# Four graph layers on one core: the order of steps with and without messages in layers 2 and 3

## The chip, the core and the metric

One core of a Trainium2 chip. The metric is the device time of one launch in microseconds (us). The kernel before: median 3794.36 us of two runs (3790.74 and 3797.99).

## The reference

20000 nodes with 256 features, 5000 edges sorted by target. Four graph layers follow one another, each added to its input and normalised by row. The change touches the last two, here cut to their core:

```python
# layer 2: three hops of mean aggregation; layer 3: three hops with degree weights and self loops
h = x @ W_in + b_in
for l in range(3):
    agg = segment_sum(h[src], dst) / max(deg, 1)
    h = relu(agg @ W_agg[l] + h @ W_self[l] + b_hid[l])
x = layernorm(x + h @ W_out + b_out)

h = x
for W, b in ((W1, b1), (W2, b2), (W3, b3)):      # 256 -> 512 -> 512 -> 256
    h = relu(segment_sum((h @ W)[src] * norm, dst) + own_weight * (h @ W) + b)
x = layernorm(x + h)
```

## The kernel before, in words

Nodes that no edge touches are done densely first (to about 1600 us). The 10000 rows that stand for the edges' ends, 5000 for one end and 5000 for the other, go through layers 0 and 1 (`layers01`) and then through layers 2 and 3 (`layers23`, from about 2250 us to the end). `layers23` works in steps of C = 500 rows (four groups of R = 125). A step is written (layer, hop, half, n): three hops, two halves of 5000 rows, ten steps n in each half. In layer 2 the rows of half 1 get messages, in layer 3 those of half 0; the other half of each hop has none. This text calls a step with messages M and one without F, and writes (2,1) for hop 1 of layer 2. An M step of a hop reads rows of both halves of the hop before; an F step reads only its own 500 rows, which the step of the same half and n wrote one hop earlier.

The order is written out by hand in `steps` (L1650): in each hop all F, then all M; between the layers four empty places (`PAUSE`). Each engine runs through the same list in one loop over k, and touches several neighbours of k in a fixed order:

- SP, place k: loads the own rows of step k+3 from the table of the hop before (`s_line`), after step k has left the same one of three buffers `ow`; writes back the own rows that were gathered for k+1 (only hops (2,0) and (3,0): `gathered`, `s_swap`); loads the residual rows of k+1 in (2,2) and (3,2).
- POOL, place k: gathers for step k+3, by four indirect DMAs for own rows in (2,0) and (3,0) and four for messages (three buffers `ms`, counted by messages); before the messages it waits in `hop_stored` until the hop before is in memory. Then, in this order, the addition of `b_out` to the residual of k (2,2), the root of the variance of step k-1 (2,2), or the four scatters of step k-1 into the output and the root of step k (3,2).
- PE, place k: transposes of the messages of k+1, transposes of the own rows of k+1 (in M steps of (3,1) behind the products of k: `late`), the products of k, the second products of k-1 (W_out in (2,2), W3 in (3,1)). Eight banks of PSUM go round in the order of use.
- ACT, place k: scales own rows of k+2 (layer 3), copies transposed own rows of k+1 out of PSUM, normalises step k-2 of (2,2), applies relu to k-1 and stores it, evacuates the products of k in (2,2) and (3,1), copies and stores the second products of k-1 in (3,1), normalises k-1 in (3,2).
- DVE, place k: weighs the messages of k+2 (L2096), makes the running sums of k+1 (L2109 to L2114), adds them to the own rows where both share a weight (`with_own`, L2124), evacuates the products of k, and makes the sums and statistics of k-1 in (2,2) and of k in (3,2).

Every engine is in order: what stands behind a wait in this list waits too. The lines of the profile's rows: L1871 gathers, L1868 the copy of indices ahead of them, L1880 the end of the root, L1921 scatters, L1937 transposes of own rows, L1949 of messages, L1969 products of (2,0) and (2,1), L55 first products of (2,2) and (3,1), L1986 products of (3,0), L2014 second products.

Of the kernel before, what the change touches and what calls it, by code (L numbers as in the profile page):

```python
# [13 lines left out]
P = 128  # L14
R = 125
J = 4
# [1628 lines left out]
def layers23(nc, K, A, S):  # L1645
# [9 lines left out]
    hop = 2 * half  # L1655

    def there(k):
# [62 lines left out]
    LAST = 4  # L1720
    scattered = on_slot(lambda k: kind(k) == (3, 2), LAST, 16 * J)

# [31 lines left out]
    with ExitStack() as ctx:  # L1754
        sb, ps, sem = scopes(nc, ctx, "l23")
        seg = [sb(f"seg{i}", [P, K["E"] + 1], BF16) for i in range(2)]
        ow, ms = ([sb(f"{n}{i}", [R, J * 2 * D]) for i in range(3)] for n in ("ow", "ms"))
# [28 lines left out]

        ends = t + [y[i][:, 0:J * D].rearrange("p (j d) -> p j d", j=J) for i in range(2)]

        def end_rows(k):
            return ends[k % LAST] if kind(k) == (3, 2) else t[k % 2]  # L1790

        def mean_read(e, k):
            if k in norms and kind(k) == (2, 2):
                e.wait_ge(s_x3, ntail[k])
            elif k in norms:
                e.wait_ge(s_out, nlast[k])

        def bank(use):
# [30 lines left out]
        @block.sync  # L1829
        def _(e):  # L1830
            for i in range(2):
                e.dma_start(seg[i][:], S["seg16"][i:i + 1, :].broadcast_to([P, K["E"] + 1])).then_inc(s_seg, 16)
            e.dma_start(bias1[:], A["L2_gnn_b_hid"][1].unsqueeze(0).broadcast_to([R, D])).then_inc(s_bias, 16)
            e.dma_start(biasG[:], A["L3_gnn_b1"].unsqueeze(0).broadcast_to([R, 2 * D])).then_inc(s_bias, 16)
            for k in range(-3, END + 3):
                n = k + 3
                if there(n) and not gathered(n):
                    if there(k):
                        if scaled(k) and turned(k) and gathered(k):
                            e.wait_ge(s_self, nscaled[k])  # L1840
                        elif turned(k):
                            e.wait_ge(s_To, nturned[k])
                        else:
                            e.wait_ge(s_own, nlast[k])
                        if gathered(k):
                            e.wait_ge(s_swap[k % 3], swapped[k])
                    e.wait_ge(s_st[(n - hop) % 2], stored[n - hop])
                    src = {(2, 1): S["H"][1], (2, 2): S["H"][2], (3, 1): S["G"], (3, 2): S["Z"]}[kind(n)]
                    move(e, rows(ow[n % 3], n), rows_of(src, row(n)), s_line[n % 3])
                n = k + 1  # L1850
                if there(n) and gathered(n):
                    e.wait_ge(s_fetch[n % 3], fetched[n])
                    move(e, rows_of(S["X2s"] if kind(n) == (2, 0) else S["X3s"], row(n)), rows(ow[n % 3], n),
                         s_swap[n % 3])
                if there(n) and kind(n) in ((2, 2), (3, 2)):
                    if there(n - 2) and kind(n - 2) == (2, 2):
                        e.wait_ge(s_sum, ntail[n - 2])
                    elif there(n - 2) and kind(n - 2) == (3, 2):
                        e.wait_ge(s_t, nlast[n - 2])
                    e.wait_ge(s_swap[(n - 2 * hop) % 3], swapped[n - 2 * hop])  # L1860
                    move(e, res[n % 2], rows_of(S["X2s"] if kind(n) == (2, 2) else S["X3s"], row(n)), s_res[n % 2])
            for i in range(LAST):
                e.wait_ge(s_sc[i], hop * 16 * J // LAST)

        @block.gpsimd
        def _(e):
# [6 lines left out]
            def root(n):  # L1873
                mean_read(e, n - 2)
                ln_pool(e, K, L[n % 2], norms[n])
                e.wait_ge(L[n % 2]["s_rstd"], norms[n])
                e.tensor_tensor(nm[n % 2][:, :], L[n % 2]["mv"][:, :, 0], L[n % 2]["rstd"][:, :], ALU.mult)\
                    .then_inc(s_mr[n % 2], 1)
                e.wait_ge(s_mr[n % 2], norms[n])
                e.tensor_scalar(nm[n % 2][:, :], nm[n % 2][:, :], -1.0, None, ALU.mult).then_inc(s_nm[n % 2], 1)  # L1880

            for k in range(-3, END + 2):
# [14 lines left out]
                if there(n) and msg(n):  # L1897
                    q = nmsg[n] - 1
                    if q >= 3:
                        e.wait_ge(s_Tm, q - 2)  # L1900
                    if n >= hop:
                        hop_stored(e, n)
# [10 lines left out]
                if there(n) and kind(n) == (3, 2):  # L1913
                    if n - LAST in scattered:
                        e.wait_ge(s_sc[n % LAST], scattered[n - LAST])
                    e.tensor_copy(ir[n % LAST][:], K["nodeU"][:, steps[n][2], steps[n][3] * J:(steps[n][3] + 1) * J])\
                        .then_inc(s_ir[n % LAST], 1)
                    e.wait_ge(s_ir[n % LAST], scattered[n] // (16 * J))
                    e.wait_ge(s_out, nlast[n])
                    for j in range(J):  # L1920
                        e.indirect_dma_start(A["out"], bass.IndirectOffsetOnAxis(ap=ir[n % LAST][:, j:j + 1], axis=0),  # L1921
                                             end_rows(n)[:, j, :], None).then_inc(s_sc[n % LAST], 16)
                if there(k) and kind(k) == (3, 2):
# [96 lines left out]
        def _(e):  # L2020
# [7 lines left out]
            def own_T(n):  # L2028
                e.wait_ge(s_To, nturned[n])
                if there(n - 2) and mains(n - 2):  # L2030
                    e.wait_ge(s_M, nmain[n - 2])
                for b in range(blocks(n)):
                    e.activation(owT[n % 2][:, b, :], bank((n, "o", b))[:, 0:C], ACT.Copy).then_inc(s_ea, 1)  # L2033

            for k in range(-2, END + 3):
                n = k + 2
                if there(n) and scaled(n):
                    own_there(e, n)
                    if gathered(n):
                        if nscaled[n] > 2:  # L2040
                            e.wait_ge(s_To, nturned[k])
                        else:
                            e.wait_ge(s_st3[n % 2], stored3[3 * hop - 2 + n % 2])
                        out = t[n % 2]
# [21 lines left out]
                if there(k) and kind(k) in ((2, 2), (3, 1)):  # L2066
                    bias, f = (K["b_hid2"], hT[k % 2]) if kind(k) == (2, 2) else (K["b2"], hT[k % 2])
                    if there(k - 2) and seconds(k - 2):
                        e.wait_ge(s_c, 2 * nsecond[k - 2])
# [4 lines left out]
                if there(n) and kind(n) == (3, 1):  # L2074
                    if n - 2 in stored:
                        e.wait_ge(s_st[n % 2], stored[n - 2])
                    for b in range(2):
# [9 lines left out]
        def _(e):  # L2087
# [10 lines left out]
            def sums(n):  # L2098
# [6 lines left out]
                e.wait_ge(s_Tm, q + 1)  # L2105
                if q >= 2 and there(n - 2) and msg(n - 2):
                    e.wait_ge(s_M, nmain[n - 2])
                for b in range(nb):
# [9 lines left out]
            def with_own(n):  # L2118
                e.wait_ge(s_ag, nmsg[n])
                e.wait_ge(s_To, nturned[n])  # L2120
                if there(n - 2):
                    e.wait_ge(s_M, nmain[n - 2])
                for b in range(blocks(n)):
# [3 lines left out]
            def main_out(k):  # L2127
                if k - 2 in stored and kind(k) != (3, 2):
                    e.wait_ge(s_st[k % 2], stored[k - 2])
                for b in range(mains(k)):  # L2130
# [21 lines left out]
            for k in range(-2, END + 3):  # L2152
# [12 lines left out]
                if there(k) and kind(k) == (3, 2):  # L2165
                    e.drain()
                    if k - LAST in scattered:
                        e.wait_ge(s_sc[k % LAST], scattered[k - LAST])
                    elif k % LAST >= 2:
                        e.wait_ge(s_st[k % 2], max(stored[c] for c in stored if c % 2 == k % 2))  # L2170
                    if msg(k):
# [12 lines left out]
                    e.wait_ge(s_t, nlast[k])  # L2184
                    mean_read(e, k - 2)
                    ln_stats(e, L[k % 2], norms[k], end_rows(k))
                n = k - 1
                if there(n) and kind(n) == (2, 2):
                    e.wait_ge(s_x2b, ntail[n])
                    if n - 2 in stored3:  # L2190
                        e.wait_ge(s_st3[n % 2], stored3[n - 2])
                    for b in range(2):
# [3 lines left out]
                    e.drain().then_inc(s_sum, 1)  # L2196
                    mean_read(e, n - 2)
                    ln_stats(e, L[n % 2], norms[n], t[n % 2])
# [63 lines left out]
```

## Time and profile before

| | before |
|---|---|
| runs, median (lowest to highest) | 3794.36 us (3790.74 to 3797.99) |
| the profiled execution | 3800.27 us, of it 3798.1 us span |
| busy PE, DVE, ACT, POOL | 77%, 55%, 24%, 53% |
| mean granted clock of PE | 0.852 |
| DMA | 323.59 MB, mean 85 GB/s |

The span reaches from the first to the last instruction. "Busy" is time in which an instruction of the engine runs. The granted clock is a share of 2.4 GHz. A wait is put down to what released it.

### The profile page before, as it was taken

The page shows a single profiled execution, that of the slowest core. Times are in us where ns is not written, and L with a number is a line of the kernel's source. Part 1 is how long each engine was busy: PE and PEld are TensorE (multiplying, and loading weights), DVE is VectorE, ACT ScalarE, POOL GpSimd, SP SyncE. Part 2 cuts the span into 40 slices and gives each one's busy share as a digit, 9 for nine tenths or more (in the row PEclk, how much of TensorE's full clock was granted, in tenths as well). Part 3 has the DMA queues.
Part 4 walks back from the last instruction along what each step waited for, and adds up shares of the span by engine and source line. Part 5 has one row for each costly group of instructions (what it writes and reads, how often), then busy time and mean ns, then how long its engine had stood idle before and what let it go on. Part 6 is the DMA issues. An engine that isn't in the chain of part 4 may idle for free. (4 is left out here: it accounts for less than half of the span.)

```text
span 3798.1 us, 37685 instructions
## 1 busy us (share of the span) xinstructions
PE 2911.2 (77%) x11677; PEld 1990.5 (52%) x11677; DVE 2075.2 (55%) x4927; ACT 901.2 (24%) x1497; POOL 1997.0 (53%) x2034
## 2 busy tenths in 40 slices
PE   2765799999999858855396857899978799999021
PEld 2444466666555536645285635687644356666021
DVE  3886666666667313588625953564544610344364
ACT  0100222222222212322231112134323232322221
POOL 0511677777776357645681248663867710120686
PEclk7988899999999978877575558999989899999555
DMA  3000011111110023222440237576748752342443
GB/s 122 12 1 12 17 23 22 22 22 22 22 22 17 12 62 77 74 55 71 113 116 25 71 113 196 151 217 169 174 119 238 198 139 68 101 109 67 130 120 91
DMA packets 303165, 323.59 MB, mean 85 GB/s; under 512 B 99697, under 2 KB 254360, under 8 KB 302378
## 3 DMA queue, kind: packets, MB, share of 16 engines
q0 software_dynamic: 117120, 115.20, 13.0%
q1 hardware_dynamic: 111832, 124.56, 12.2%
q10 hardware_dynamic: 74060, 81.94, 7.4%
q8 instruction: 77, 1.26, 0.1%
q14 instruction: 76, 0.62, 0.1%
HBM read 197.20 MB, written 123.30 MB: 84 GB/s over the span
## 5 line engine op out<-in xcount | busy, mean ns | idle before, releaser
L2109 DVE TENSOR_TENSOR_SCAN l_agg<-l_seg,l_carry,l_ring 128x500 f32<-128x500 bf16 x140 | 167.0, 1240 | 203.7 <-PE l_ring L1949 196.4
L55 PE MATMUL l_ring<-l_owT,k_W 128*128 128x500 f32 x640 | 271.6, 582 | 0.0
L304 PE MATMUL dense_ring<-dense_g,k_W 128*128 128x500 f32 x640 | 271.5, 582 | 0.0
L1949 PE MATMUL l_ring<-k_ident,l_ms 125*128 125x125 f32 x560 | 86.3, 306 | 233.9 <-DVE l_ms L2096 208.8
L1871 POOL DMA_INDIRECT l_ow<-X,l_io x160 | 198.9, 1243 | 49.7 <-issue 35.6
L1949 PEld LDWEIGHTS l_ring<-k_ident,l_ms 125*128 125x128 f32 x560 | 72.2, 159 | 253.6 <-DVE l_ms L2096 217.2
L304 PEld LDWEIGHTS dense_ring<-dense_g,k_W 128*128 128x128 f32 x640 | 121.6, 190 | 139.0 <-issue 138.0
L55 PEld LDWEIGHTS l_ring<-l_owT,k_W 128*128 128x128 f32 x640 | 120.1, 190 | 137.5 <-issue 137.3
L370 ACT ACTIVATE dense_g<-dense_ring,k_b 128x500 f32<-128x500 f32 x160 | 108.2, 676 | 345.1 <-PE dense_ring L304 345.1
L1937 PE MATMUL l_ring<-k_ident,l_ow 125*128 125x125 f32 x880 | 118.9, 283 | 79.5 <-DMA l_ow<-X,l_io 73.3
L2033 ACT ACTIVATE l_owT<-l_ring 128x500 f32<-128x500 f32 x180 | 94.8, 586 | 356.8 <-PE l_ring L1937 354.7
L1969 PE MATMUL l_ring<-k_Wself,l_owT 128*125 128x256 f32 x640 | 168.7, 405 | 11.6 <-ACT l_owT L2033 8.3
L1868 POOL COPY l_ix<-k_m1s 125x4 uint32<-125x4 uint32 x20 | 3.7, 187 | 304.8 <-PE l_ring L1949 262.6
L1937 PEld LDWEIGHTS l_ring<-k_ident,l_ow 125*128 125x128 f32 x880 | 104.6, 148 | 100.8 <-DMA l_ow<-X,l_io 77.2
L1986 PE MATMUL l_ring<-k_W,l_owT 128*125 128x512 f32 x320 | 151.3, 628 | 0.2
L304 PE MATMUL dense_ring<-dense_h,k_Wself 128*128 128x500 f32 x320 | 149.8, 592 | 0.9 <-ACT dense_h L370 0.9
L304 PE MATMUL dense_ring<-dense_x3T,k_W 128*128 128x500 f32 x320 | 148.9, 590 | 0.1
L65 PE MATMUL dense_pA<-k_W,dense_g 128*125 128x256 f32 x640 | 143.4, 382 | 1.5 <-ACT dense_g L370 1.5
L1969 PEld LDWEIGHTS l_ring<-k_Wself,l_owT 128*125 128x125 f32 x640 | 125.6, 202 | 32.8 <-ACT l_owT L2033 13.8
L2014 PE MATMUL l_ring<-k_W,l_hT 128*125 128x256 f32 x640 | 141.3, 379 | 0.0
L1456 ACT ACTIVATE l_y<-l_y,l_nm,l_nB_rstd 125x256 f32<-125x256 f32 x160 | 82.9, 589 | 219.2 <-POOL l_nm L1242 219.2
L2096 DVE TENSOR_TENSOR l_ms<-l_ms,k_norm 125x1024 f32<-125x1024 f32 (+1 forms) x30 | 47.3, 1577 | 159.7 <-DMA l_ms<-Z,l_ix 73.1
(440 smaller groups left out, 7305.9 us busy)
## 6 DMA issues: line engine op xcount, KB each, us to landing
X<-l_y ACTq DMA_DIRECT2D x40, 448.0 KB
H<-l_y ACTq DMA_DIRECT2D x40, 448.0 KB
l_ow<-H SPq DMA_DIRECT2D x40, 448.0 KB
G<-l_y ACTq DMA_DIRECT2D x20, 896.0 KB
l_ow<-G SPq DMA_DIRECT2D x20, 896.0 KB
l_own<-X SPq DMA_DIRECT2D x20, 448.0 KB
X2s<-l_ow SPq DMA_DIRECT2D x20, 448.0 KB
l_res<-X2s SPq DMA_DIRECT2D x20, 448.0 KB
```

Of the source, the lines that this page charges most:

```text
L55: mm = e.matmul(out, w[:, k, m * P:(m + 1) * P], xT[:, k, :], start=first and k == 0, stop=last and k == blocks - 1)
L65: mm = e.matmul(out[0:R, j, :], xT[:, k, j * R:(j + 1) * R], w[:, k, :], start=k == 0, stop=k == blocks - 1)
L304: mm = e.matmul(ring[:, slot[n], 0:C], wt[:, k, m * P:(m + 1) * P], xin[:, k, :], start=k == 0, stop=k == nb - 1)
L370: e.activation(out[:, m, :], ring[:, slot[n], 0:C], f, bias=bias[:, m:m + 1]).then_inc(s_ev, 1)
L1871: e.indirect_dma_start(buf[:, j, :], None, tab, bass.IndirectOffsetOnAxis(ap=ib[:, j:j + 1], axis=0)).then_inc(s_row, 16)
L1937: mm = e.transpose(bank((n, "o", b))[:, j * R:(j + 1) * R], src[:, j, b * P:(b + 1) * P], K["ident"][0:R, 0:R])
L1949: mm = e.transpose(bank((n, "m", b))[:, j * R:(j + 1) * R], rows(ms[q % 3], n)[:, j, b * P:(b + 1) * P], K["ident"][0:R, 0:R])
L1969: mm = e.matmul(tiles((k, "M", j // 2))[:, j % 2, :], x[:, b, j * R:(j + 1) * R], w[:, b, :], start=a == 0 and b == 0, stop=a == len(terms ...
L1986: mm = e.matmul(bank((k, "M", j))[0:R, :], xT[:, b, j * R:(j + 1) * R], K["W1"][:, b, :], start=b == 0, stop=b == DB - 1)
L2014: mm = e.matmul(tiles((n, "c", j // 2))[:, j % 2, :], hT[n % 2][:, b, j * R:(j + 1) * R], w[:, b, :], start=b == 0, stop=b == nb - 1)
L2033: e.activation(owT[n % 2][:, b, :], bank((n, "o", b))[:, 0:C], ACT.Copy).then_inc(s_ea, 1)
L2109: e.tensor_tensor_scan(a[:, b, :], sg[:, c * C:(c + 1) * C], bank((n, "m", b))[:, 0:C], carry[:, b:b + 1], ALU.mult, ALU.add).then_inc(s_e ...
```

## The change

`steps` is put together in another way. The first hop's F steps of a layer stay ahead. Then the M steps of hops 0 and 1 are woven with the F steps of the hop behind: after each second M comes one F, and what is left of the F stands behind the last M. At the end of each layer come the M steps of hop 2. So each layer runs F(0); M M F M M F M M F M M F M M F F F F F F with M of hop 0 and F of hop 1; the same with M of hop 1 and F of hop 2; M(2). The pause between the layers stays.

Since neighbours in the list are now of different hops, waits that named step k-2 or the step 20 places back look up the step meant (`last`, `hop_ago`, `products_read`, `y_free`, and `hop_stored` by kind). Buffers by step number (`ow`, `y`, `t`, `owT`, `hT`) go on by step number. The four buffers of the last rows are counted by (3,2) steps, and two of them lie in the flags of layer 2 (`wide_seg`) instead of `y`, which (3,1) steps still use.

```diff
-    steps = [(2, l, h, n) for l in range(3) for h in (0, 1) for n in range(half)]
-    PAUSE = 4
-    steps += [None] * PAUSE
-    steps += [(3, l, h, n) for l in range(3) for h in (1, 0) for n in range(half)]
+    PAUSE, BETWEEN = 4, half // 2
+
+    def part(layer, l, h):
+        return [(layer, l, h, n) for n in range(half)]
+
+    def woven(busy, free):
+        out = []
+        for i, step in enumerate(busy):
+            out.append(step)
+            out += free[i * BETWEEN // half:(i + 1) * BETWEEN // half]
+        return out + free[BETWEEN:]
+
+    steps = []
+    for layer, h in ((2, 1), (3, 0)):
+        steps += [None] * PAUSE if steps else []
+        steps += part(layer, 0, 1 - h)
+        steps += woven(part(layer, 0, h), part(layer, 1, 1 - h))
+        steps += woven(part(layer, 1, h), part(layer, 2, 1 - h))
+        steps += part(layer, 2, h)
...
+    def last(k, there_is, ring=2):
+
+        return next((c for c in range(k - ring, -1, -ring) if there(c) and there_is(c)), None)
...
+    def end_slot(k):
+        return (nlast[k] - 1) % LAST
+
+    def hop_ago(k):
+        layer, l, h, n = steps[k]
+        return at[layer, l - 1, h, n]
...
-        ends = t + [y[i][:, 0:J * D].rearrange("p (j d) -> p j d", j=J) for i in range(2)]
+        wide_seg = seg[1][0:R, 0:4 * J * D].bitcast(F32).rearrange("p (i j d) -> p i j d", i=2, j=J)
+        ends = t + [wide_seg[:, i, :, :] for i in range(2)]
...
+        def y_free(e, n):
+            k = last(n, lambda c: c in stored)
+            if k is not None:
+                e.wait_ge(s_st[k % 2], stored[k])
+
+        def products_read(e, k):
+            if k >= 0 and nmain[k]:
+                e.wait_ge(s_M, nmain[k])
...
         def hop_stored(e, k):
-            before_it = [c for c in range(k) if there(c) and kind(c) != kind(k)]
-            for c in before_it[-2:]:
-                if kind(c) == (2, 2):
-                    e.wait_ge(s_st3[c % 2], stored3[c])
-                else:
-                    e.wait_ge(s_st[c % 2], stored[c])
+            made = {(2, 1): (2, 0), (2, 2): (2, 1), (3, 0): (2, 2), (3, 1): (3, 0), (3, 2): (3, 1)}[kind(k)]
+            s_made, table = (s_st3, stored3) if made == (2, 2) else (s_st, stored)
+            for i in range(2):
+                e.wait_ge(s_made[i], max(table[c] for c in range(END) if there(c) and kind(c) == made and c % 2 == i))
...
-                    e.wait_ge(s_st[(n - hop) % 2], stored[n - hop])
+                    e.wait_ge(s_st[hop_ago(n) % 2], stored[hop_ago(n)])
...
-                    if n - LAST in scattered:
-                        e.wait_ge(s_sc[n % LAST], scattered[n - LAST])
+                    i = end_slot(n)
+                    if nlast[n] > LAST:
+                        e.wait_ge(s_sc[i], scattered[n] - 16 * J)
...
-                if there(n - 2):
-                    e.wait_ge(s_M, nmain[n - 2])
+                products_read(e, n - 2)
```

## Rows read from the trace of the kernel before

**Rows 1.** Busy time by stage: (2,0) M, (2,1) M, (3,0) M, (3,2) from its gathers; columns in line one.

```profile
core 0: us, PE busy (x) PEld busy (x) DVE busy (x) ACT busy (x) POOL busy (x), PEclk, DMA share, GB/s
2328.20:2461.10 132.90, 101.86 (x458) 82.22 (x458) 74.94 (x101) 21.11 (x30) 94.38 (x84) 0.87 0.59 153
2510.00:2593.20 83.20, 82.10 (x458) 72.87 (x457) 63.41 (x71) 20.22 (x30) 46.29 (x35) 1.00 0.66 178
2906.90:3047.90 141.00, 105.42 (x314) 53.95 (x313) 86.36 (x112) 34.86 (x47) 97.42 (x87) 0.85 0.75 200
3583.00:3798.10 215.10, 39.98 (x160) 33.13 (x160) 113.75 (x191) 45.99 (x96) 164.62 (x173) 0.50 0.43 106
```

**Rows 2.** Chain that ended last, an F of (3,1), and its last F: start, us, what.

```profile
3095.52 13.42 PE l_ring L55 x32
3108.94 6.91 PE l_ring L2014 x32
3115.84 1.71 PE l_ring L1937 x16
...
3249.75 13.42 PE l_ring L55 x32
```

**Rows 3.** Timeline of POOL in (3,2): start, us, engine, line, operation, [idle before].

```profile
3517.30 1.32 POOL L1921 DMA_INDIRECT out_dram<-l_t,l_ir  x1 [24.48 <-ACT l_t L2024]
...
3528.86 1.32 POOL L1921 DMA_INDIRECT out_dram<-l_t,l_ir  x1 [2.89 <-ACT l_t L2024]
...
3582.97 0.18 POOL L1868 COPY l_ix<-k_m1s 125x4 uint32<-125x4 uint32 x1
```

**Rows 4.** Timeline where (2,0) passes into (2,1) and on: PE and POOL.

```profile
2468.82 1.02 PE L1937 MATMUL l_ring<-k_ident,l_ow 125*128 125x125 f32 x8
...
2473.13 1.02 PE L1937 MATMUL l_ring<-k_ident,l_ow 125*128 125x125 f32 x8
...
2476.23 0.19 POOL L1868 COPY l_ix<-k_m2d 125x4 uint32<-125x4 uint32 x1 [33.05 <-DMA H<-l_y]
...
2517.29 1.10 PE L1969 MATMUL l_ring<-k_Wself,l_owT 128*125 128x256 f32 x4 [1.10 <-ACT l_owT L2033]
```

**Rows 5.** Timeline of PE in (3,0), the first two M steps.

```profile
2905.99 1.07 PE L1949 MATMUL l_ring<-k_ident,l_ms 125*128 125x125 f32 x8 [0.70 <-DVE l_ms L2096]
...
2907.75 7.03 PE L1986 MATMUL l_ring<-k_W,l_owT 128*125 128x512 f32 x16
...
2925.42 1.90 PE L1937 MATMUL l_ring<-k_ident,l_t 125*128 125x125 f32 x8 [1.25 <-DVE l_owT L2124]
2927.11 8.53 PE L1986 MATMUL l_ring<-k_W,l_owT 128*125 128x512 f32 x16
```

**Rows 6.** Timeline where (2,2) passes from F to M: PE, POOL, DVE.

```profile
2647.75 3.62 PE L2014 MATMUL l_ring<-k_W_out,l_hT 128*125 128x256 f32 x16
...
2656.17 0.19 POOL L1868 COPY l_ix<-k_m2d 125x4 uint32<-125x4 uint32 x1
...
2661.54 1.21 POOL L1871 DMA_INDIRECT l_ms<-H,l_ix  x1 [0.30 <-issue]
...
2669.27 1.23 DVE L2096 TENSOR_TENSOR l_ms<-l_ms,k_inv 125x1024 f32<-125x1024 f32 x1 [7.48 <-DMA l_ms<-H,l_ix]
...
2670.55 1.82 PE L1949 MATMUL l_ring<-k_ident,l_ms 125*128 125x125 f32 x8 [3.85 <-DVE l_ms L2096]
...
2680.89 1.22 DVE L2096 TENSOR_TENSOR l_ms<-l_ms,k_inv 125x1024 f32<-125x1024 f32 x1 [7.17 <-DMA l_ms<-H,l_ix]
...
2684.97 1.20 DVE L2114 SCALAR_TENSOR_TENSOR l_agg<-l_seg,l_agg 128x1000 f32<-128x1000 bf16 x1
```

**Rows 7.** POOL's gathers in the M steps of (2,1) (from 2510 to 2570).

```profile
DMA to landing us min/median/max: 4.0/5.0/6.6
```

**Rows 8.** POOL's first twelve gathers for (2,1) (from 2476 to 2497).

```profile
DMA to landing us min/median/max: 5.7/6.8/7.4
```

**Rows 9.** Timeline in the M steps of (3,1): own transposes, then DVE's addition.

```profile
3334.24 1.87 PE L1937 MATMUL l_ring<-k_ident,l_ow 125*128 125x125 f32 x16
...
3336.21 2.43 DVE L2124 TENSOR_TENSOR l_owT<-l_ring,l_agg 128x500 f32<-128x500 f32 x4 [7.91 <-PE l_ring L1937]
```

More of the change, by code:

```diff
@@ L1649, in layers23 @@
     half = K["E"] // C
-    steps = [(2, l, h, n) for l in range(3) for h in (0, 1) for n in range(half)]
-    PAUSE = 4
-    steps += [None] * PAUSE
-    steps += [(3, l, h, n) for l in range(3) for h in (1, 0) for n in range(half)]
+    PAUSE, BETWEEN = 4, half // 2
[14 more added lines that the diff above has]
+        steps += part(layer, 2, h)
     END = len(steps)
     hop = 2 * half
+    at = {step: k for k, step in enumerate(steps) if step is not None}
     def there(k):
@@ L1720, in layers23, with normed_kind, in_t @@
     LAST = 4
-    scattered = on_slot(lambda k: kind(k) == (3, 2), LAST, 16 * J)
+    scattered = {k: 16 * J * ((nlast[k] - 1) // LAST + 1) for k in range(END) if there(k) and kind(k) == (3, 2)}
+    msg_at = [k for k in range(END) if there(k) and msg(k)]
+    def last(k, there_is, ring=2):
+        return next((c for c in range(k - ring, -1, -ring) if there(c) and there_is(c)), None)
+    def normed_kind(k):
+        return kind(k) in ((2, 2), (3, 2))
+    def in_t(k):
+        return kind(k) == (2, 2) or (scaled(k) and gathered(k))
+    def end_slot(k):
[3 more added lines that the diff above has]
+        return at[layer, l - 1, h, n]
     def pe_uses(k):
@@ L1855, in _ @@
                 if there(n) and kind(n) in ((2, 2), (3, 2)):
[L1856 to L1860, printed above, removed]
+                    c = last(n, normed_kind)
+                    if c is not None and kind(c) == (2, 2):
+                        e.wait_ge(s_sum, ntail[c])
+                    elif c is not None:
+                        e.wait_ge(s_t, nlast[c])
+                    c = hop_ago(hop_ago(n))
+                    e.wait_ge(s_swap[c % 3], swapped[c])
                     move(e, res[n % 2], rows_of(S["X2s"] if kind(n) == (2, 2) else S["X3s"], row(n)), s_res[n % 2])
@@ L1900, in _ @@
                         e.wait_ge(s_Tm, q - 2)
-                    if n >= hop:
+                    if kind(n) != (2, 0):
                         hop_stored(e, n)
@@ L2039, in _ @@
                     if gathered(n):
-                        if nscaled[n] > 2:
-                            e.wait_ge(s_To, nturned[k])
+                        c = last(n, in_t)
+                        if kind(c) == (2, 2):
+                            e.wait_ge(s_st3[c % 2], stored3[c])
                         else:
-                            e.wait_ge(s_st3[n % 2], stored3[3 * hop - 2 + n % 2])
+                            e.wait_ge(s_To, nturned[c])
                         out = t[n % 2]
@@ L2067, in _ @@
                     bias, f = (K["b_hid2"], hT[k % 2]) if kind(k) == (2, 2) else (K["b2"], hT[k % 2])
-                    if there(k - 2) and seconds(k - 2):
+                    if k >= 2 and nsecond[k - 2]:
                         e.wait_ge(s_c, 2 * nsecond[k - 2])
@@ L2074, in _ @@
                 if there(n) and kind(n) == (3, 1):
[L2075 to L2076 removed]
+                    y_free(e, n)
                     for b in range(2):
@@ L2105, in sums @@
                 e.wait_ge(s_Tm, q + 1)
-                if q >= 2 and there(n - 2) and msg(n - 2):
-                    e.wait_ge(s_M, nmain[n - 2])
+                if q >= 2:
+                    products_read(e, msg_at[q - 2])
                 for b in range(nb):
@@ L2127, in main_out @@
             def main_out(k):
-                if k - 2 in stored and kind(k) != (3, 2):
-                    e.wait_ge(s_st[k % 2], stored[k - 2])
+                if kind(k) != (3, 2):
+                    y_free(e, k)
                 for b in range(mains(k)):
@@ L2166, in _ @@
                     e.drain()
[L2167 to L2170, printed above, removed]
+                    if nlast[k] > LAST:
+                        e.wait_ge(s_sc[end_slot(k)], scattered[k] - 16 * J)
+                    elif end_slot(k) < 2:
+                        e.wait_ge(s_To, nturned[max(c for c in range(END) if there(c) and in_t(c))])
                     if msg(k):
```

37 lines of the change are left out of this document (19 added, 18 removed).

## The prediction, made before the changed kernel ran

> **What bounds the kernel now.** I read the page first: its slices show a TensorE (PE) that is nearly full until about 3510 us and then almost idle. The change touches layers 2 and 3 alone (about 2250 us to the end), so I cut that stretch into its stages [rows 1]. F is a step without messages, M one with messages; ten of each make a hop.
>
> The stages have different limits. The M steps of hop (2,0) take 132.9 us, 13.3 us each; POOL issues eight gathers in each (own rows and messages). The M steps of (2,1) take 83.2 us, and PE is busy for 82.1 of them. The M steps of (3,0) take 141.0 us, 14.1 us each, again eight gathers, and PE is busy 105.4 us at a mean granted clock of 0.85. After that the chain that ended last is PE alone [rows 2]: an F step of (3,1) is 13.42 + 6.91 + 1.71 = 22.04 us of PE, and the first products of the last F start at 3249.75.
>
> After PE's end comes (3,2), which has almost nothing for PE (clock 0.50, the lower level, 1.2 of 2.4 GHz [rows 1]). Its F steps follow each other every 11.56 us, from scatter to scatter [rows 3]: four scatters, the root of the variance on POOL, the normalisation on ACT, for which POOL's next scatter waits. Ten F steps stand behind the last product; from the seventh on POOL also gathers (first at 3582.97). From there 14 rounds take 215.1 us [rows 1]: four without gathers, so ten of (215.1 - 46.2) / 10 = 16.9 us. So PE idles while POOL and the DMAs work, and POOL idles while PE works.
>
> **The change part by part.** The new list runs, for the first two hops of each layer, M0 M1 F0 M2 M3 F1 M4 M5 F2 M6 M7 F3 M8 M9 F4 F5 to F9, where F belongs to the next hop. F4 follows the last M, so four F steps are covered and six stand behind. No step's instructions change. A moved F takes along its line load and, in (2,2) and (3,2), its residual load on SP; its transposes and products on PE; its evacuations on ACT and DVE; its store on ACT's queue, and in (2,2) and (3,2) its root on POOL; in (3,2) also four scatters.
>
> *(3,2), F under the M steps of (3,1).* An M there is 23.75 us of PE (an F's 22.04 and 1.71 of message transposes), and POOL has four gathers in it. In a pair's 47 us F's scatters and root (11.56 us with ACT's part) fit. Behind PE's end remain F4 to F9 and the M steps. ACT is in order, F4's normalisation stands behind the copies of the last Z rows, so F4 starts where F0 starts now. Four rounds go: 4 x 11.56 = 46 us. The first gathers wait until all Z rows are stored. POOL reaches them two rounds (23 us) after its first scatter; from the last product (2468.8) to POOL's release by a store (2476.23) it is 7.4 us in (2,0) [rows 4], so nothing is added; without the cover it would be those 7 us. Term -46 us, bounds -46 to -39.
>
> *(3,1), F under the M steps of (3,0).* An M costs PE two groups of eight transposes (1.76 us by the starts, 2905.99 to 2907.75) and 6.9 us of products [rows 5], 8.6 us. A group F M M is 22.0 + 17.2 = 39.2 us of PE, against 2 x 14.1 = 28.2 us of POOL and DMA: PE becomes the limit, and its waits are filled. M1's own transposes start at 2925.42 [rows 5]; they take 1.7 us, M0's products 8.5 (slow clock), F0's transposes 1.7, M1's products 6.9: 2944.2. Four groups, 156.8 us: 3101.0. F5's transposes 1.7: F4's products start at 3102.7, F9's 13.4 + 1.7 + 4 x 22.04 = 103.3 us later, at 3206.0, against 3249.75 now [rows 2]. That is 43.8 us; I take 43. If gathers and F didn't overlap at all, the gain would be 0. Bounds -45 to 0. POOL has 11 us of slack a group, so somewhat slower gathers cost nothing.
>
> *(2,2), F under the M steps of (2,1).* This one loses. A round of POOL is gathers, addition for the residual, root of the step before. An F's root needs its second product and DVE's statistics, and the gathers of the M five places on stand behind it. [Rows 6] show the chain once today, where (2,2) passes from F to M: an F's second product ends at 2651.4, POOL turns to the gathers behind the root at 2656.17, issues the last at 2661.54, DVE has it at 2669.27 (7.7 us), PE has idled 3.85 us. DVE weighs the new messages before it makes the sums of the M before, and needs 5.3 us for both (2680.89 to 2686.17). Woven, the chain runs from F0, F1 and F2 to M5, M7 and M9: 10.2 us to the last issue, 5.5 landing (median 5.0 in this hop [rows 7], 7.7 above), 5.3 of DVE, 21.0 us. PE's own work in that time is an F's transposes, an M's products, four groups of transposes of the next two M's, and an F's first products. An F of (2,1) takes 4.31 us (2468.82 to 2473.13 [rows 4]): 0.86 of transposes and 3.45 of products, as many as an F's first here; an M has twice as many products, 6.9. So 0.86 + 6.9 + 4 x 0.86 + 3.45 = 14.6 us. Stall 6.4 us, three times. PE restarts slowly: after its 3.85 us eight transposes took 1.82 us [rows 6] against 1.02 to 1.07 [rows 4, 5], so 0.8 us more each. Term 3 x 7.2 = +22. Bounds: 0 if the root comes early, +32 with 7.7 us of landing and 1.5 of slow clock.
>
> *(2,1), F under the M steps of (2,0).* A pair takes POOL 26.6 us, a group PE 2 x 8.6 + 4.3 = 21.5 us: F is covered. Behind the last M POOL is released at 2476.23 [rows 4]. The second M's last message gather is issued 11.6 us later (twice the 5.4 us of [rows 6] and one gather), lands after 6.8 us [rows 8], then 5.3 us of DVE: the first M's products can start at 2499.9, and six F steps at 4.3 us fit before. Now they start at 2517.29 [rows 4]: -17 us. One price is new: the own rows have three buffers by step number, and every third is now an F's, so gathers wait for the M two before, no longer three. Eight gathers 12.2 us, landing 4 to 7, weighing 1.2, transposes 1.8 make 19 to 22 us, and up to 6.9 more where PE is inside another M, against 26.6. Behind that wait on POOL stand the messages of the same M, for which DVE and then PE wait. I take 0.75 us a group, 3 us. Term -14, bounds -17 to -5.
>
> *The M steps of (3,1) themselves.* DVE's addition of the sums (2.43 us, 0.26 us behind the own transposes) hides today under the 6.9 us of second products of the step before [rows 2, 9]. The second M of a pair now follows an F of (3,2), which has none. PE waits 2.7 us, four times; with 0.8 us for the clock 14 us. Bounds 0 to +20.
>
> The clock's 0.8 us at these seven waits is 5.6 us of the sum. The Trainium skill, page "TensorE: Matmul & The Clock Gate", section "Loop structure matters more than you think", speaks against weaving of this kind: waits for data between matmuls let the clock fall to its lower level. The trace agrees for the wait of 3.85 us and shows none of 2.7 us; by the rule all seven pay, as summed, and if the four short ones didn't, the sum would be 3.2 us better.
>
> The rest costs nothing: the buffers for the last rows move to flags of layer 2 that layer 3 doesn't read, and the rewritten waits name the same events.
>
> Sum: -46 - 43 + 22 - 14 + 14 = -67 us. The profiled execution took 3800.27 us (span 3798.1), so 3733 on its scale; the median of the runs, 3794.36, is 5.9 lower and gives **3727 us**.
>
> **Rivals.**
> - *The small waits do not appear* (0.20). If POOL's chain in (2,1) stays hidden, -89 us, 3705; if DVE's addition does too, 3691. For it: landings reach down to 4.0 us in that hop [rows 7]. Against: even then 15.5 + 4.0 = 19.5 us exceed 14.6.
> - *The woven (3,0) doesn't run at PE's pace* (0.16). ACT in its order has the scaling of own rows, the stores of G and F's evacuations; SP moves F's loads between the write-backs of own rows. Half of the gain lost: 3748; all: 3770. For it: 0.75 of the DMA time is taken in that stage [rows 1], and F adds a load and a store. Against: 11 us of slack a group.
> - *Slower: two buffers for own rows are too few* (0.04). In both gathering hops the chain gather, write-back, buffer free, next gather would set the pace, at POOL's wait before the own gathers. Rows say only that it is under 3 x 13.3 = 40 us now, as three buffers carry that pace; two carry 26.6 us in (2,0) and 39.2 in (3,0). Eight groups: 8.4 us more in each eats the 67 us, and from there on it is slower (3794 and more); 18 us more make it over 2% slower.
> - *The forecast* (0.60), own range 3711 to 3745.
>
> **How the numbers follow.** About 2% (76 us, 3718.5) is what a measurement of this kernel can tell from no change. The forecast lies 8 us short of that line; I put 0.11 of its 0.60 beyond it, and all of the first rival's 0.20: faster 0.31. Slower by over 2% 0.03, the rest, 0.66, within 2%. Range 3702 to 3766: it leaves out the lower end of the first rival and the far ends of the second and third, about 2 in 10. Every bound on one side would give 3686 and 3802.
>
> **What would show it.** Behind PE's end 14 rounds of 16.9 us and less, only two of 11.56 before the first gather, and that gather about 28 us after the end, confirm the 46 us. PE without gaps, at full clock, 39 us a group from M2 of (3,0) on, confirm the 43; gaps before the message transposes refute them. In (2,1) three waits of PE, 4 us on the weighing and 2.4 on the sums, 32 us a group instead of 24.9, confirm the loss; none refute it. In (3,1) four waits of about 3 us on DVE's addition. POOL waiting for the write-back of own rows would show the third rival. I would be wrong most easily on the layer-2 terms, which nearly cancel and rest on one passage each.

## The result, and the profile after

The changed kernel takes 3752.45 us (median of two runs, 3749.31 and 3755.59), against 3794.36: a ratio of 0.989 (95% interval 0.987 to 0.992), about 1% faster. The forecast of 3727 was 25 us too good; its range, 3702 to 3766, holds the time. Measured again beside other kernels, the changed kernel came to 3749.7 us, ratio 0.987 (0.986 to 0.989).

The profiled execution took 3749.31 us (span 3747.5, 3798.1 before). The table cuts both spans at the same events, read from the timelines of PE: the first own transposes of each part, the last products of an F of (3,1), and the last second product ("PE's end").

| stretch | before | after | change | forecast |
|---|---|---|---|---|
| up to the first F of (2,0) | 2259.5 | 2256.3 | -3 | 0 |
| to the first M of (2,1) | 250.5 | 238.2 | -12 | -14 |
| to the first M of (2,2) | 162.2 | 197.0 | **+35** | **+22** |
| to the first M of (3,0) | 234.7 | 242.4 | +8 | 0 |
| to the last products of F of (3,1) | 342.9 | 296.9 | -46 | -43 |
| to PE's end | 263.0 | 278.1 | +15 | +14 |
| to the end of the span | 285.4 | 238.6 | -47 | -46 |
| sum | | | -51 | -67 |

Three gains and one small loss came as summed. The loss in (2,1) was larger than summed. A single row is good to a few us only: in a second profiled execution of the changed kernel (it was measured again, below) the second row is 231.2 us and the sixth 284.6, while the others lie within 2 us of this table. Busy time by stage of the changed kernel (the views of [rows 1]): (2,1) M with its F, (3,0) M with (3,1), (3,1) M, and all behind PE's end.

```profile
core 0: us, PE busy (x) PEld busy (x) DVE busy (x) ACT busy (x) POOL busy (x), PEclk, DMA share, GB/s
...
2494.50:2691.50 197.00, 168.18 (x779) 132.89 (x777) 90.10 (x149) 58.73 (x98) 84.63 (x85) 0.92 0.56 152
...
2933.90:3244.10 310.20, 305.25 (x1082) 178.74 (x1082) 102.68 (x125) 97.96 (x151) 114.37 (x104) 0.98 0.54 153
3244.10:3508.90 264.80, 253.64 (x1009) 165.84 (x1007) 134.37 (x164) 69.40 (x112) 69.93 (x71) 0.99 0.44 117
3508.90:3747.50 238.60, 39.98 (x160) 33.11 (x160) 119.87 (x209) 50.61 (x105) 177.30 (x189) 0.50 0.42 106
```

In (3,0) PE now works 305.25 of 310.20 us at a clock of 0.98; before, it was busy 105.42 of 141.00 in the M steps of (3,0) at 0.85. In the stretch of (2,1) it now idles 29 of 197 us, at a mean clock of 0.92; before, it was busy 82.10 of the 83.20 us of the M steps there, at full clock. The tail, on POOL's timeline of the changed kernel (it answers [rows 3]):

```profile
3513.42 1.31 POOL L1967 DMA_INDIRECT out_dram<-l_t,l_ir  x1 [21.73 <-ACT l_t L2070]
...
3525.24 1.31 POOL L1967 DMA_INDIRECT out_dram<-l_t,l_ir  x1 [2.91 <-ACT l_t L2070]
...
3533.74 1.34 POOL L1916 DMA_INDIRECT l_ms<-Z,l_ix  x1 [0.53 <-POOL l_ix L1913]
```

There are two rounds of scatters before the first gather of Z, six before, and that gather comes 25 us after PE's end.

Two waits of PE are new in their stages. The summaries of PE's waits, first in the woven part of (2,1) (2512 to 2645), then in the M steps of (3,1) (3244 to 3509):

```profile
PE l_ring L1995 <- DVE l_ms L2141: 18.9, 3, 6.6
PE l_ring L2015 <- ACT l_owT L2078: 2.2, 3, 0.8
...
PE l_ring L55 <- DVE l_owT L2168: 11.1, 4, 2.8
```

Columns: who waits for whom, us in total, times, longest. In (2,1) there are three waits for weighed messages, as many as forecast. In (3,1) there are four of 2.79 us for DVE's addition, at 2.7 forecast.

The chain of one of the three waits of (2,1), out of the timelines of PE, POOL and DVE (it answers [rows 6]):

```profile
2570.14 3.62 PE L2060 MATMUL l_ring<-k_W_out,l_hT 128*125 128x256 f32 x16
...
2576.12 0.38 DVE L92 BATCH_NORM_AGGREGATE l_n_mv<-l_n_stats 125x2 f32<-125x6 f32 x4
2576.42 1.19 DVE L2141 TENSOR_TENSOR l_ms<-l_ms,k_inv 125x1024 f32<-125x1024 f32 x1
...
2576.67 1.03 POOL L127 TENSOR_SCALAR l_n_vare<-l_n_mv 125x4 f32<-125x4 f32 x1 [17.53 <-DVE l_n_mv L92]
...
2579.39 0.18 POOL L1913 COPY l_ix<-k_m2d 125x4 uint32<-125x4 uint32 x1
2580.09 1.33 POOL L1916 DMA_INDIRECT l_ms<-H,l_ix  x1 [0.51 <-POOL l_ix L1913]
...
2584.77 1.22 POOL L1916 DMA_INDIRECT l_ms<-H,l_ix  x1 [0.30 <-issue]
...
2591.49 1.23 DVE L2141 TENSOR_TENSOR l_ms<-l_ms,k_inv 125x1024 f32<-125x1024 f32 x1 [9.24 <-DMA l_ms<-H,l_ix]
...
2592.77 1.93 PE L1995 MATMUL l_ring<-k_ident,l_ms 125*128 125x125 f32 x8 [6.19 <-DVE l_ms L2141]
...
2597.08 1.10 PE L2015 MATMUL l_ring<-k_Wself,l_owT 128*125 128x256 f32 x4 [0.72 <-ACT l_owT L2078]
```

An F's second product ends at 2573.76. DVE's statistics are done at 2576.50, POOL's root at 2579.44. Only then do the gathers of the M five places on leave. POOL had stood idle for 17.53 us before the root. PE idles 6.19 us.

### The profile page after: what moved, and what is told of

The parts are those of the page before. It is cut to its first block and busy times, and to the rows that moved or that the text cites. A ratio compares the mean times of both kernels' runs of the same rounds, so it can differ in the third digit from the quotient of the medians.

```text
span 3747.5 us, 37706 instructions
## 1 busy us (share of the span) xinstructions
PE 2907.6 (78%) x11677; PEld 1991.5 (53%) x11677; DVE 2080.1 (56%) x4927; ACT 899.7 (24%) x1497; POOL 2000.3 (53%) x2034
## 5 line engine op out<-in xcount | busy, mean ns | idle before, releaser
L127 POOL TENSOR_SCALAR l_n_vare<-l_n_mv 125x4 f32<-125x4 f32 x40 | 14.9, 372 | 274.8 <-issue 234.3
L2032 PE MATMUL l_ring<-k_W,l_owT 128*125 128x512 f32 x320 | 143.7, 602 | 0.0
L2015 PEld LDWEIGHTS l_ring<-k_Wself,l_owT 128*125 128x125 f32 x640 | 124.0, 199 | 28.8 <-ACT l_owT L2078 10.2
L525 POOL DMA_INDIRECT dense_spb<-list,dense_idxp x80 | 106.0, 1325 | 57.9 <-POOLq L522 37.6
```

Source lines behind the costliest of these rows:

```text
L525: e.indirect_dma_start(spb[:, c:c + 1], None, S["list"], bass.IndirectOffsetOnAxis(ap=idxp[:, c:c + 1], axis=0)).then_inc(s_sp, 16)
L2015: mm = e.matmul(tiles((k, "M", j // 2))[:, j % 2, :], x[:, b, j * R:(j + 1) * R], w[:, b, :], start=a == 0 and b == 0, stop=a == len(terms ...
L2032: mm = e.matmul(bank((k, "M", j))[0:R, :], xT[:, b, j * R:(j + 1) * R], K["W1"][:, b, :], start=b == 0, stop=b == DB - 1)
```

## The experiments

Lengths of a stretch are cut as in the table. Times are medians, ratios those to the kernel before on the same chip; the median of before was 3795.4 to 3797.1 us beside all of them, so the ratios can be set side by side.

**Each weave taken back alone.** Four kernels, each the changed one with one pair of hops as before, here (2,1) with (2,2):

```diff
         for i, step in enumerate(busy):
             out.append(step)
-            out += free[i * BETWEEN // half:(i + 1) * BETWEEN // half]
-        return out + free[BETWEEN:]
+            if busy[0][:2] != (2, 1):
+                out += free[i * BETWEEN // half:(i + 1) * BETWEEN // half]
+        return out + (free[BETWEEN:] if busy[0][:2] != (2, 1) else free)
```

> The changed kernel, with the weave of (2,1) with (2,2) taken back: the ten M of (2,1), then the ten F of (2,2). The other three weaves stand. Theory (the gathers of a later M stand behind the root of an F of (2,2) on POOL, and PE, DVE and POOL wait for each other in a chain): the stretch from the first M of (2,1) to the first M of (2,2), 162.2 us in the kernel before and 197.0 in the changed one, goes back to 162, and the time to 3718 us (3752.45 - 34.8), a ratio to the kernel before of 0.980. By the forecast's own size for that chain (22 us) it is 3730 us, ratio 0.983. Rival (the loss is no matter of this order, the F of (2,2) only cost more wherever they stand): the stretch stays above 185 and the time above 3745 us.

> The changed kernel, with the weave of (2,0) with (2,1) taken back alone. Theory (F of (2,1) in the M steps of (2,0) is covered work): 13 us come back, 3765 us, ratio 0.992; the stretch up to the first M of (2,1) is 12 to 14 us longer. Rival (that gain is only given on to the wait at the next passage, so that it is worth nothing in the sum): 3752 us.

> The changed kernel, with the weave of (3,0) with (3,1) taken back alone. Theory (an F of (3,1) is 9.2 us of PE work that M steps of (3,0) leave room for): 43 to 46 us come back, 3795 to 3798 us, ratio 1.000 to 1.001, and the stretch from the first M of (3,0) to the last products of F of (3,1) goes from 296.9 us to 340-343. Rival (the woven M steps of (3,0) run slower and give part of it back elsewhere): under 3785 us.

> The changed kernel, with the weave of (3,1) with (3,2) taken back alone. Theory (five rounds of scatters on POOL leave the tail, 46 us, and the M steps of (3,1) lose 14 to 15 us to waits for DVE's addition): 31 to 33 us come back, 3784 us, ratio 0.9973; the tail after PE's last product goes from 238.6 to 285 us and the stretch from the last products of F of (3,1) to PE's end from 278 to 263. Rival (the 15 us of that stretch are no waits for the addition but come with the weave of (3,0)): the stretch stays at 275 or more and the time is at 3798 us.

| taken back | median, us | ratio (95%) | its own stretch, changed kernel → this, us | change there, us |
|---|---|---|---|---|
| (2,1) with (2,2) | 3712.0 | 0.979 (0.977-0.982) | first M of (2,1) to first M of (2,2): 197.0 → 165.3 | -32 |
| (2,0) with (2,1) | 3759.9 | 0.991 (0.989-0.992) | first F of (2,0) to first M of (2,1): 238.2 → 251.5 | +13 |
| (3,0) with (3,1) | 3786.3 | 0.997 (0.996-0.999) | first M of (3,0) to first M of (3,1): 310.1 → 353.2 | +43 |
| (3,1) with (3,2) | 3768.9 | 0.994 (0.992-0.995) | first M of (3,1) to the end: 503.4 → 534.3 | +31 |

By stretches the four are as the theory had them. Without the weave of (2,1) the kernel is 38 us faster than the changed one's 3749.7. In that stretch PE is busy again (windows of this kernel):

```profile
2493.90:2659.10 165.20, 157.86 (x778) 126.05 (x777) 90.30 (x149) 58.07 (x98) 90.23 (x85) 0.99 0.68 181
```

For the last pair both halves of the term show. The M steps of (3,1), now without F, take 249.7 us with PE busy throughout, 15 us less, and the tail takes 46 us more:

```profile
3232.00:3481.70 249.70, 249.70 (x1009) 164.33 (x1007) 117.20 (x124) 61.99 (x96) 35.19 (x35) 1.00 0.35 97
3481.70:3766.30 284.60, 40.04 (x161) 33.14 (x160) 136.84 (x249) 59.02 (x121) 206.75 (x225) 0.51 0.44 111
```

So the 15 us belong to that weave, and the rival (they come with (3,0)) falls. The 46 us are four rounds of scatters, six before the first gather of Z against two, and not the five of the expectation. All four medians came out below the expected times, by 5 to 15 us. Those of the last three moved less than their stretches: +10, +37 and +19 us against 3749.7, and not 13, 43 and 31. In the fourth kernel's trace the missing 12 us lie in stretches that no edit touched: (2,0) 3.6 us shorter than in the first trace of the changed kernel, the woven (2,1) 4.7, (3,0) 3.2.

**The changed kernel again**, as the base of the next three.

> The changed kernel once more, beside the next three, as their base. By its two runs, 3752 us, ratio 0.989. The four runs that each took one weave back came out 8 to 14 us under what that base and the stages of the traces give, so if the base was high by that much, 3738 to 3744 us, ratio 0.985 to 0.987.

3749.7 us, ratio 0.987: the base was 3 us high, not 8 to 14, and the rest of the gap between medians and stretches stays open. The woven (2,1) took 197.1 us again. The M steps of (3,1) up to PE's end took 271.2 us here, 264.8 in the first trace, with the same four waits of 2.79 us but a lower clock:

```profile
3238.60:3509.80 271.20, 260.06 (x1009) 168.08 (x1007) 134.33 (x164) 69.40 (x112) 69.75 (x71) 0.96 0.44 114
```

**POOL's order.** All weaves stay; the root of a woven F of (2,2) goes behind the gathers that stood behind it.

```diff
-                n = k - 1
-                if there(n) and kind(n) == (2, 2):
-                    root(n)
+                for n in (k - 2, k - 1):
+                    if there(n) and kind(n) == (2, 2) and (there(n + 1) and kind(n + 1) == (2, 1)) == (n == k - 2):
+                        root(n)
+                n = k - 1
```

> The changed kernel with all its weaves, but in the woven part of (2,1) with (2,2) POOL takes the root of an F of (2,2) one place later, behind the four gathers of the M three places on. Theory (the loss is POOL's order: gathers that stand behind a root): the three stalled groups of M, M and F (34 to 36 us) come to 25, as the first one, the stretch from the first M of (2,1) to the first M of (2,2) falls from 197 to about 165 us, and the time is within 5 us of the one with that weave taken back, 3712 us. Rival (the loss is late landing and slow operations where DVE and POOL work at once): the groups stay above 30 us, and the time at 3735 us or more.

3720.4 us, ratio 0.980 (0.978 to 0.981): 29 us less. That is 8 us above the kernel without this weave, where at most 5 were expected; the two intervals overlap. The intervals between F0, F1, F2, F3 and F4 on PE, 24.9, 36.1, 33.9 and 34.3 us in the changed kernel, are 25.1, 24.9, 24.9 and 24.9. The stretch is 167.4 us. PE has no wait in the woven part (the summary of its waits from 2509 to 2612 has no line), and its clock is back:

```profile
2492.10:2659.50 167.40, 159.82 (x778) 127.41 (x777) 90.12 (x149) 58.37 (x98) 88.79 (x85) 0.98 0.68 179
```

The rival, late landing as the cause, is refuted: here the gathers of (2,1) landed later than in the changed kernel, and nobody waited for them. POOL's gathers here, from 2510 to 2605, and, below, those of the changed kernel from 2535 to 2645 (20 gathers, median 4.7 us):

```profile
DMA to landing us min/median/max: 4.3/6.5/10.8
```

```profile
l_ms<-H,l_ix POOLq DMA_INDIRECT x20, 4.7
```

It also shows what the weave of (2,1) is worth without its loss: nothing that can be told. A group M, M, F takes 24.9 us, and the whole stretch 167.4 (164.0 in the kernel further below that has the later root and eight F), where the unwoven order takes 162.2 to 167.6 in four traces. PE is the limit in both.

**A longer root.** Four needless powers (1.07 us each) in the first four woven roots, once in the changed kernel and once with the later root.

```diff
...
                 e.wait_ge(L[n % 2]["s_rstd"], norms[n])
+                if kind(n) == (2, 2) and there(n + 1) and kind(n + 1) == (2, 1):
+                    for i in range(4):
+                        e.tensor_tensor(nm[n % 2][:, :], L[n % 2]["vare"][:, :], K["mhalf"][:, :], ALU.pow)\
+                            .then_inc(s_slow, 1)
+                        e.wait_ge(s_slow, 4 * steps[n][3] + i + 1)
```

> The changed kernel, where POOL does four needless powers more (some 1.13 us each, 4.5 us together) in each of the first four woven roots of F of (2,2), before the result of the root is given on. Theory (gathers behind a root set the pace of the chain): of the four roots three have gathers behind them that PE waits for, so the three stalled groups of M, M and F grow by 4.5 us each, from 34-36 to 38.5-40.5 us, and the time by 13 to 14 us against the same kernel without the powers (3749.7 us, ratio 0.987): 3763 us, ratio 0.991. Rival (the root only takes part in a wait that late landing ends): less than half of it, below 3756 us.

> The same four powers in each of the four woven roots, but with the root one place later, behind the gathers. Theory: nothing waits for that root that PE waits for, the groups stay at 25 us and the time at 3720 us (ratio 0.980), within 3 us. Rival (any longer root costs, wherever it stands): 3733 us.

In the changed kernel: 3757.2 us, 7.5 more, ratio 0.989 (0.988 to 0.991), so between the two expectations. The stretch grew by 14.4 us (211.5). PE's three waits for the messages went from 18.9 to 29.0 us in all:

```profile
PE l_ring L2000 <- DVE l_ms L2146: 29.0, 3, 10.4
```

That is 3.4 us a group of the 4.3 that four powers take in the trace (4.5 was assumed), and 4.5 more fell on an F behind the weave, where PE waited 2.6 us for a copy of ACT and then worked slowly; that had not been counted. A root that is in the way is paid for, though not in full.

With the later root: 3732.5 us, 12 more, ratio 0.984 (0.982 to 0.985). This is the rival's 3733; the theory's 3720 was wrong. PE now waits for ACT (PE's waits, 2510 to 2612):

```profile
PE l_ring L2021 <- ACT l_owT L2084: 8.1, 2, 6.2
```

The longer of the two on the timelines of POOL, ACT and PE:

```profile
2576.48 0.25 POOL L1930 TENSOR_SCALAR l_nm<-l_nm 125x4 f32<-125x4 f32 x1
...
2576.76 2.07 ACT L2076 ACTIVATE l_t<-l_t,l_nm,l_n_rstd 125x256 f32<-125x256 f32 x4 [12.43 <-POOL l_nm L1930]
...
2581.96 1.07 ACT L2084 ACTIVATE l_owT<-l_ring 128x500 f32<-128x500 f32 x2 [1.16 <-issue]
...
2583.12 2.04 PE L2021 MATMUL l_ring<-k_Wself,l_owT 128*125 128x256 f32 x4 [6.21 <-ACT l_owT L2084]
```

ACT works in order. F's normalisation (L2076) waits 12.43 us for the root, and behind it stand its store, a relu with its store, and the copy of M's own rows that PE needs (L2084). So the root has two queues behind it: on POOL the gathers, on ACT the copies. With the later root the second has just enough slack, and 4.3 us more use it up.

**More F among the M steps of (3,1).** Two of the three leave (2,1) unwoven, so their base is 3712.0 us; that of the kernel with the later root is 3720.4. Two weave eight F in place of five (this edit on top of the first experiment's, and on top of the later root); the third weaves six in three pairs, each behind three M.

```diff
...
-        out = []
+        out, between = [], 8 if busy[0][:2] == (3, 1) else BETWEEN
...
-                out += free[i * BETWEEN // half:(i + 1) * BETWEEN // half]
+                out += free[i * between // half:(i + 1) * between // half]
...
```

> The weave of (2,1) with (2,2) taken back, and in (3,1) with (3,2) eight F are woven between the ten M, not five. Theory (each F of (3,2) that is ahead of the tail takes a round of scatters of 11.6 us from it, and costs its M step 3.5 us of waiting for DVE's addition): 3 x (11.6 - 3.5) = 24 us less than with that weave taken back alone, 3688 us; the tail after PE's last product from 238 to 204 us, the stretch of (3,1) M from 278 to 288. Rival (POOL is busy already among the M of (3,1), and the F more that are woven in hold up their gathers): the stretch of (3,1) M grows by 30 us or more, and the time stays at 3710 us or rises.

> Both edits on the changed kernel: the later root, and eight F of (3,2) among the M of (3,1). Theory: the two lie in other stages and add up, so by 24 us under the kernel with the later root alone, 3688 us. Rival for the first part: as for the later root alone, 3712 us or more.

```diff
             out.append(step)
-            out += free[i * BETWEEN // half:(i + 1) * BETWEEN // half]
-        return out + free[BETWEEN:]
+            if busy[0][:2] == (3, 1):
+                out += free[2 * (i // 3):2 * (i // 3) + 2] if i % 3 == 2 else []
+            elif busy[0][:2] != (2, 1):
+                out += free[i * BETWEEN // half:(i + 1) * BETWEEN // half]
+        return out + [step for step in free if step not in out]
```

> The weave of (2,1) with (2,2) taken back, and in (3,1) with (3,2) six F are woven in three pairs, each behind three M: M M M F F M M M F F M M M F F M, and four F behind. Theory (the wait for DVE's addition comes once at each passage from F to M, and a round of scatters leaves the tail with each F): three waits of 2.8 us in place of four, one round of 11.6 us less in the tail, so 11.6 + 3.6 = 15 us less than with five single F (3712 us): 3697 us, ratio 0.975; the tail after PE's last product from 238 to 227 us, the stretch from the first own transposes of (3,1) M to the last from 233 to about 230. Rival (as with eight F: own rows that two F in a row hold up come in bursts beside the gathers, and landing grows to 10 us and more): the stretch grows by 8 us or more and nothing is left of the gain, 3708 us or above.

Eight F: 3718.6 us (0.979, 0.978 to 0.980), and 3718.4 with the later root (0.979). The tail fell by 21.7 us (238.7 → 217.0), but the stretch from the first M of (3,1) to PE's end grew by 30.2 (265.0 → 295.2), as the rival had it; 22 us of that are more idle time of PE. PE's waits there, 3210 to 3500:

```profile
PE l_ring L1996 <- DVE l_ms L2142: 14.4, 3, 5.6
PE l_ring L55 <- DVE l_owT L2169: 10.7, 7, 2.8
PE l_ring L2061 <- DVE l_agg L2155: 7.3, 1, 7.3
```

SP's loads on its timeline at one place:

```profile
3301.47 0.31 SPq L1058 DMA_DIRECT2D l_ow<-G  x1
3301.82 0.52 SPq L1059 DMA_DIRECT2D l_ow<-G  x1
3302.44 0.31 SPq L1058 DMA_DIRECT2D l_ow<-Z  x1
3302.79 0.95 SPq L1059 DMA_DIRECT2D l_ow<-Z  x1
3303.84 1.08 SPq L1058 DMA_DIRECT2D l_res<-X3s  x1
3304.96 1.35 SPq L1059 DMA_DIRECT2D l_res<-X3s  x1
```

The landing of POOL's 24 gathers of G in that stretch, with eight F and, below, with five:

```profile
DMA to landing us min/median/max: 3.9/9.3/14.9
```

```profile
DMA to landing us min/median/max: 3.9/4.7/6.1
```

With every second step an F, SP's loads for two steps and a residual leave within 5 us, here beside the gathers of 3299 to 3304, which took 9.4 to 12.8 us to land. PE then waits for messages, which it doesn't with five F. That the burst of loads causes the late landing is read from their coincidence; it wasn't tried alone.

Pairs: 3711.4 us (0.977, 0.975 to 0.979), not to be told from 3712.0. The tail fell by 16.7 us, the stretch before it grew by 18.0. Landing was not at fault (median 4.4 us). PE's wait for DVE's addition, four times 2.79 us with single F, became

```profile
PE l_ring L55 <- DVE l_owT L2171: 19.7, 5, 8.3
```

Behind a single F, the second product of the M before still stands between the next M's transposes and its products, and covers DVE's sums. Behind a pair it has run already: PE waits 4.6 us for the sums and the addition of the first M, 1.1 us at the second, and 8.3 once. The count of one wait of 2.8 us per passage was wrong.

## Why the prediction was right or wrong

**(3,2) under (3,1), -46: right** (-47 in the span, -46 in the fourth kernel). Four rounds of scatters left the tail, and nothing was added where POOL waits for the last Z rows.

**(3,1) under (3,0), -43: right** (-46; -43 when taken back). A group takes 39.2 to 39.4 us of PE against 39.2 forecast, and the rival that PE wouldn't hold its pace falls. The third rival, two buffers for own rows, would have shown here as groups above 39 us.

**M steps of (3,1), +14: right** in the waits; that the part of the clock fits too is partly luck. There were four waits of 2.79 us; after two of them the products took 15.1 to 15.2 us in place of 13.6, together 14.4. The forecast had put 0.8 us on each of the four. The price of the clock changes from execution to execution. In the eight traces with these four waits, 20 of the 32 waits were followed by slow products. In the second execution of the changed kernel it was all four (15.35 to 16.71 us). The eight stretches are 13 to 22 us longer than without this weave. The row of the first wait:

```profile
3326.84 15.23 PE L55 MATMUL l_ring<-l_owT,k_W 128*128 128x500 f32 x32 [2.79 <-DVE l_owT L2168]
```

**(2,1) under (2,0), -14: right** (-12 and -13). The eleven traces with this weave have 231 to 239 us in the stretch, the two without it 251, so it can't be read closer than 12 to 20. In the sum, twice 5.4 us and one gather make 12.0 us, not 11.6, which moves the term by less than half a us.

**(2,2) under (2,1), +22: right in sign, place and number of waits, too small in size.** In the table the stretch grew by 35 us. Over all traces it takes 191 to 197 us with this weave as it was made (five traces) and 162 to 168 without it (four), about 29 us more. The stalled groups account for that: they took 36.1, 33.9 and 34.3 us against 24.9, which is 30 in all, or 9 to 11 a group against the 7.2 of the forecast.

The mis-sized step is the chain of 21.0 us. Measured from the end of F's second product to M's products it is 23.3 us (2573.76 to 2597.08): 11.0 to the last issue (10.2 assumed), 6.7 landing (5.5 assumed; the median of the hop was 5.0, and [rows 6] had 7.7), 5.6 on DVE and to PE's products (5.3). So each link was a little short, and the landing, 1.2 us, was the largest part: in each of the three stalled rounds the last three of the four gathers took 6.5 to 7.1 us, well above the median. The 0.8 us on the way to the last issue are one slow operation of the root (last section).

The price of the restart was also too low: both groups of eight transposes after the wait were slow (1.93 and 1.87 us against 1.02), 1.8 us in place of 0.8. They lie inside the chain, so they don't come on top of it: 23.3 less the 14.6 of PE's own work is 8.7 us a group, 6.9 of idle time and 1.8 of slow transposes. In the first group the products were slow too (9.36 us against 7.07). The upper bound of the forecast, +32, lay nearer; its own terms, 8.6 and 1.5 us a group, make 30.

**What wasn't in the sum: +8 from the first M of (2,2) to the first M of (3,0).** Nothing in that stretch had changed. In the other kernels' traces it is 232 to 249 us without a pattern in the edits, against 234.7 in the one trace of before; what sets it stays open. The last part of the miss is the scale: the profiled execution of before was 5.9 us above the median, that of after 3.1 below it, which is 9 us between 3727 and 3752.

**The rivals.** "The small waits do not appear" had 0.20 and fell; the prediction had already said against it that 19.5 us exceed 14.6. The reason why the forecast fell short of 2% was the weave it had named as the loss. Without it the kernel takes 3712 us, 0.979 (0.977 to 0.982).

**The clock.** After each of the three waits of 6 us in (2,1) the transposes ran at a granted clock of 0.50, the lower level. That agrees with the rule of the Trainium skill, page "TensorE: Matmul & The Clock Gate", section "Loop structure matters more than you think", that long waits for data between matmuls cost clock. Its example is a wait of 8 us. For the waits of 2.79 us the runs decide: the products behind two of the four in the changed kernel had a mean clock of 0.90, behind the other two 1.00. So the prediction was wrong to make all seven waits pay by that rule. It was also wrong that the trace of before shows no wait of 2.7 us. There is one in the M steps of (2,2), and the eight own transposes behind it took 1.87 us at a granted clock of 0.50, against 1.02 at full clock:

```profile
2683.62 0.62 PE L1949 MATMUL l_ring<-k_ident,l_ms 125*128 125x125 f32 x4 [2.67 <-DVE l_agg L2109]
...
2685.57 1.87 PE L1937 MATMUL l_ring<-k_ident,l_ow 125*128 125x125 f32 x8
```

## What to carry to other kernels

When a step is moved between others, list for each in-order queue what then stands behind its slowest instruction; here a root that takes POOL 2.8 us, and that first waits for PE and DVE, held back gathers on POOL and cost 29 us, and moving it one place gave them back. Weave only where the host steps leave that engine idle which the moved step needs: under (3,0), where PE was busy for 75% of the time, it took 43 us out of the stretch (37 out of the time), and under (2,1), where PE was busy for 99%, nothing even without the stall. More of what pays can stop paying at once: eight F instead of five shortened the tail by 22 us and made the stretch in front of it 30 us longer.

## What the runs showed of the hardware

POOL's first operation of the root took 1.03 us in the woven group shown above, where DVE's weighing of the messages (2576.42, 1.19 us) runs beside it; the same operation took 0.22 us in the tail of the same kernel:

```profile
3520.24 0.22 POOL L127 TENSOR_SCALAR l_n_vare<-l_n_mv 125x4 f32<-125x4 f32 x1
```

The Trainium skill, page "SBUF — State Buffer", section "SBUF: two separate sides", says that DVE and GpSimd share a pair of ports that one of them holds for a whole instruction; a DVE operation with two SBUF inputs does so against a GpSimd operation that reads SBUF. The rows agree, since the weighing has two such inputs and POOL's operation, which reads SBUF, ends just after it. In the other two stalled groups the operation took 1.03 and 1.04 us, again beside the weighing. It made the chain of each of the three 0.8 us longer, and the forecast had left it out.
